# Graph network kernel: four value buffers in the second layer's scatter, counting over seven chunks

**Profiler page.** How to read it: one execution, slowest core, us unless ns; L and a number is a source line. 1 busy time by engine, 2 the same in 40 slices (tenths; PEclk the granted TensorE clock), 3 DMA queues, 4 the chain that set the end, 5 groups by cost and what they waited for, 6 DMA issues and landing times. The chain is left out here.

```text
span 5474.2 us, 101109 instructions
## 1 busy us (share of the span) xinstructions
PE 2516.8 (46%) x20890; PEld 2382.3 (44%) x20890; DVE 3088.5 (56%) x11821; ACT 2030.1 (37%) x6266; POOL 3173.7 (58%) x3164
## 2 busy tenths in 40 slices
PE   2555555555555555431333223233333434556666
PEld 2445555555555555331233223233333434555555
DVE  4785555567777777566775444443244443334445
ACT  1128898875555656653222111111111111111101
POOL 0456666677777777711777554555655556666602
PEclk9777777777777777555555666667667667778868
DMA  4444443444444443113555555556434334555533
GB/s 137 116 124 113 106 103 107 108 116 120 119 119 123 119 120 106 52 49 101 169 179 185 172 176 166 191 165 192 150 110 120 109 114 145 152 161 148 153 103 106
DMA packets 436895, 714.90 MB, mean 131 GB/s; under 512 B 76309, under 2 KB 196241, under 8 KB 436460
## 3 DMA queue, kind: packets, MB, share of 16 engines
q1 hardware_dynamic: 258506, 344.38, 22.5%
q0 software_dynamic: 100480, 208.40, 13.5%
q10 hardware_dynamic: 77522, 157.79, 8.4%
HBM read 432.19 MB, written 280.48 MB: 130 GB/s over the span
## 5 line engine op out<-in xcount | busy, mean ns | idle before, releaser
L1748 POOL DMA_INDIRECT slots<-val,idx x1568 | 1596.6, 1018 | 1045.5 <-ACT val L1710 594.6
L836 POOL DMA_INDIRECT gath<-h_table,stage x1568 | 1517.8, 968 | 609.3 <-issue 452.1
L1710 ACT ACTIVATE val<-ps_val,w_lo 128x128 f32<-128x128 f32 x1568 | 431.8, 379 | 2240.4 <-PE ps_val L1672 2142.2
L1682 PE MATMUL ps_red<-back,hi_src 128*128 128x130 f32 x2108 | 447.3, 395 | 1168.6 <-DVE hi_src L1597 1115.5
L1682 PEld LDWEIGHTS ps_red<-back,hi_src 128*128 128x128 f32 x2108 | 416.0, 300 | 1194.3 <-issue 1193.9
L1231 PE MATMUL ps_w<-spread,gath 128*128 128x128 f32 x3136 | 617.8, 378 | 431.6 <-ACT spread L1153 400.5
L1231 PEld LDWEIGHTS ps_w<-spread,gath 128*128 128x128 f32 x3136 | 577.7, 285 | 453.5 <-issue 451.9
L1217 PE MATMUL ps_pick<-tab,onehot 128*128 128x98 bf16 x9408 | 585.9, 230 | 351.3 <-DVE picked L881 322.6
L1217 PEld LDWEIGHTS ps_pick<-tab,onehot 128*128 128x128 bf16 x9408 | 546.1, 111 | 384.9 <-issue 378.7
L1672 PE MATMUL ps_val<-win,pick 128*128 128x128 f32 x3136 | 478.6, 317 | 398.9 <-DVE pick L1581 341.4
L1672 PEld LDWEIGHTS ps_val<-win,pick 128*128 128x128 f32 x3136 | 455.2, 231 | 414.4 <-issue 411.5
(11 more groups left out here) (276 smaller groups left out, 2778.0 us busy)
## 6 DMA issues: line engine op xcount, KB each, us to landing
slots<-zero_rows ACTq DMA_DIRECT2D x33, 2096.0 KB, 9.4
lo_rows<-lo_src_flat SPq DMA_DIRECT2D x196, 256.0 KB
lo_rows<-lo_dst_flat SPq DMA_DIRECT2D x196, 256.0 KB
drow<-dst_flat SPq DMA_DIRECT2D x196, 256.0 KB
slots<-zero_rows ACTq DMA_DIRECT2D x30, 1310.0 KB
back<-slots SPq DMA_DIRECT2D x100, 393.0 KB, 5.6
back<-slots SPq DMA_DIRECT2D x98, 327.5 KB, 4.3
back<-slots SPq DMA_DIRECT2D x100, 262.0 KB, 8.9
```

The lines of the kernel that those rows point to most:

```text
L836: pool.indirect_dma_start(gath[:, s, j, :], None, h_table, bass.IndirectOffsetOnAxis(ap=stage[s][:, j:j + 1], axis=0)).then_inc(s_gath[s], 16)
L1682: mm = pe.matmul(ps_red[b][:, 0:RS], own[b][:, a, :], back[b][:, a, 0:RS], start=(a == 0), stop=(a == CAPS[r] - 1))
L1710: cp = act.activation(val[:, slot, 0:D], ps_val[q][h][:, j, :], ACT.Copy, scale=w_lo[:, bass.ds((first + i * 2) * GT + h * HG + j, 1), 0])
L1748: pool.indirect_dma_start(slots[p], bass.IndirectOffsetOnAxis(ap=idx[q][:, tile:tile + 1], axis=0), val[:, q * GT + tile, :], None).then_i ...
```

**Timings so far.**

- time, median of 3 runs: 5492.38 us (5485.44 to 5499.7)
- profiled execution: 5476.04 us, span 5474.2 us, granted TensorE clock 0.715
- PE busy: 2516.8 us (46%)
- VectorE (DVE) busy: 3088.5 us (56%)
- ScalarE (ACT) busy: 2030.1 us (37%)
- GpSimd (POOL) busy: 3173.7 us (58%)
- first scatter of the second layer starts: 2587.8 us
- its last scatter starts: 5218.6 us

**Computes.**

```python
def _L0_gnn_ref(x, src, dst, W, a_src, a_dst, bias):
    h = x @ W
    raw = leaky_relu((h @ a_src)[src] + (h @ a_dst)[dst], 0.2)
    exp = jnp.exp(raw - segment_max(raw, dst)[dst])
    alpha = exp / jnp.maximum(segment_sum(exp, dst), 1e-15)[dst]
    return elu(segment_sum(h[src] * alpha[:, None], dst) + bias)

def _L1_gnn_ref(x, row, col, edge_attr, weight, bias):
    alpha = edge_attr * (jnp.concatenate([x[row], x[col]], -1) @ weight)
    sums = segment_sum(alpha, row)
    counts = segment_sum(ones, row)
    return sums / jnp.maximum(counts, 1.0)[:, None] + bias

h = relu(layernorm(x)); x = x + _L0_gnn_ref(h, src, dst, ...)
h = relu(layernorm(x)); x = x + _L1_gnn_ref(h, src, dst, edge_weight1, ...)
return x
```

**Change tried.** The second layer's `val`, `slot_f` and `idx` get four buffers (`QV = 4`) with one semaphore each, and its loops go over four groups instead of two. The tables hold 40, 60, 48, 28, 20 groups instead of 40, 60, 50, 28, 18, and each segment names its own rankings. In the first layer counting goes over seven chunks with 15 bins in each instead of five with 20, so that 28 of the first table's rankings are done in the last two chunks, beside those of the last table. `settle`, which turns ranks into slots for the first and the last table, is called at the end of the first layer; it works out the destination's window (`far`) itself, in three steps more. `own_b` lies in `src_i` now, and clearing `sums` is split between ScalarE and GpSimd. The loops of SyncE and TensorE change in the same way and are left out of the diff.

```diff
@@ -49,36 +49,37 @@
 AW = NP + W
 RW = D + 3
 RS = D + 2
-SCAT = (40, 60, 50, 28, 18)
+SCAT = (40, 60, 48, 28, 20)
 CAPS = (4, 6, 5, 3, 2)
 NR = len(SCAT)
 SA = tuple(sum(SCAT[:r]) for r in range(NR + 1))
 NSG = sum(SCAT)
+QV = 4
 RING1 = 4
 UNIT = 4
-SEGMENTS = ((0, 0, 17, 0, 0, 0), (0, 0, 3, 0, 0, 17),
-            (1, 0, 25, 4, 0, 0), (1, 0, 5, 0, 100, 25),
-            (2, 1, 20, 4, 0, 0), (2, 1, 5, 4, 80, 20),
-            (3, 2, 14, 7, 0, 0), (4, 3, 9, 11, 0, 0), (5, 4, 14, 7, 0, 0))
+SEGMENTS = ((0, 0, 9, 0, 0, 0, ((1, 11),)), (0, 0, 1, 0, 0, 9, ()),
+            (1, 0, 14, 7, 0, 0, ((2, 7),)), (1, 0, 1, 0, 0, 14, ()),
+            (2, 1, 11, 9, 0, 0, ((3, 9),)), (2, 1, 1, 0, 0, 11, ()),
+            (3, 2, 7, 14, 0, 0, ()), (4, 3, 5, 20, 0, 0, ()), (5, 4, 7, 14, 0, 0, ()))
 LAST_SCATTER = 7
-RANK_IN = {0: ((1, 6),), 1: ((2, 4),), 2: ((3, 5),), 3: (), 4: (), 5: ()}
-BLANK_IN = {0: ((1, 32),), 1: ((2, 20), (3, 12), (4, 8)), 2: (), 3: (), 4: ()}
+BLANK_IN = (((1, (16, 16, 16, 16)),), ((2, (12, 12, 12, 0)), (3, (8, 8, 4, 0)), (4, (4, 4, 4, 4))), (), (), ())
 BLANK_L0 = 32
-SLOTS = [32 * 13, 32 * 20, 20 * 30, 12 * 30, 8 * 30]
+SLOTS = [32 * 13, 64 * 10, 36 * 15, 20 * 15, 16 * 15]
 TRASH = max(SLOTS) * P
-ZEROED = 16 * (SCAT[0] // 2 + 3 * (SCAT[1] // 2))
+ZEROED = 16 * (4 * 10 + 10 * 15)
 PADT = E // P
 MAGIC = 1.5 * 2.0 ** 23
-COUNT_CHUNKS = 5
-COUNT_AT = [2 if s < 6 else 1 for s in range(CT // GT)]
+COUNT_CHUNKS = 7
+COUNT_AT = [2 if s < 1 else 1 for s in range(CT // GT)]
 BINS = sum(COUNT_AT) * COUNT_CHUNKS
+SETTLE = 10
 RANKED0 = 6 * NB
-RANKED1 = RANKED0 + 14
-RANKED = 3 * 17 * 6 + 3 * 25 * 4 + 3 * 20 * 5 + 3 * 7
-
-
-def halves(n):
-    return range(0, (n + 1) // 2), range((n + 1) // 2, n)
+RANKED1 = RANKED0 + 2 * SETTLE
+RANKED = 3 * (9 * 11 + 14 * 7 + 11 * 9) + 3 * SETTLE
+
+
+def parts(n, of):
+    return [range(n * q // of, n * (q + 1) // of) for q in range(of)]
 BIG = 1e30
 EPS = 1e-5
 SLOPE = 0.2
@@ -714,22 +715,24 @@
 
             lo, hi = SA[r] * GT, (SA[r] + SCAT[r]) * GT
             cap = float(CAPS[r] * P)
-            here, its_round = place_f[:, lo:hi], running[:, 0:hi - lo]
+            here, its_round, far = place_f[:, lo:hi], running[:, 0:hi - lo], hi_dst[:, lo:hi]
             steps = (
                 lambda: dve.scalar_tensor_tensor(its_round, bins[:, lo:hi], -cap, here, ALU.mult, ALU.add),
                 lambda: dve.tensor_scalar(its_round, its_round, 1.0 / cap, -0.5 / cap - 0.5, ALU.mult, ALU.add),
                 lambda: dve.tensor_scalar(its_round, its_round, MAGIC, None, ALU.add),
                 lambda: dve.tensor_scalar(its_round, its_round, -MAGIC, None, ALU.add),
-                lambda: dve.scalar_tensor_tensor(hi_dst[:, lo:hi], its_round, passes_col[:], neg_dl[:, lo:hi],
-                                                 ALU.mult, ALU.add),
+                lambda: dve.tensor_scalar(far, neg_dl[:, lo:hi], -1.0 / W, 0.5 / W - 0.5, ALU.mult, ALU.add),
+                lambda: dve.tensor_scalar(far, far, MAGIC, None, ALU.add),
+                lambda: dve.tensor_scalar(far, far, -MAGIC, None, ALU.add),
+                lambda: dve.scalar_tensor_tensor(far, its_round, passes_col[:], far, ALU.mult, ALU.add),
                 lambda: dve.scalar_tensor_tensor(here, its_round, -cap, here, ALU.mult, ALU.add),
                 lambda: dve.tensor_scalar(here, here, con[:, C_PART:C_PART + 1], -1.0 - TRASH, ALU.subtract, ALU.add))
             for n, step in enumerate(steps):
                 step().then_inc(s_rank, 1)
                 hold(dve, s_rank, at + (n + 1))
 
-        def blank(eng, r, i, each, semaphore):
-            eng.dma_start(slots[r][bass.ds(i * (each * P), each * P), :].rearrange(
+        def blank(eng, r, at, each, semaphore):
+            eng.dma_start(slots[r][bass.ds(at * P, each * P), :].rearrange(
                 "(p u a) c -> p u (a c)", p=P, a=UNIT),
                 zero_rows[:, :].unsqueeze(1).broadcast_to([P, each // UNIT, UNIT * RW])).then_inc(semaphore, 16)
@@ -1108,15 +1111,24 @@
                     chunk(add=c + COUNT_CHUNKS, norm=c + (COUNT_CHUNKS + 1), look=c + (COUNT_CHUNKS + 2),
                           between=lambda s: rank_bin(dve, 0, c * CG + s, s_rank, (c * CG + s) * 3))
 
-                def last_table(half):
+                def last_ranks(half):
                     def some(s):
-                        for n in range(s * 7 // 2, (s + 1) * 7 // 2):
-                            n += half * NB // 2
-                            rank_bin(dve, NR - 1, n, s_rank, (NB + n) * 3)
+                        n = (NCH - 2 - COUNT_CHUNKS + half) * CG + s
+                        done = half * (NB // 2)
+                        rank_bin(dve, 0, n, s_rank, (n + (done + s * 7 // 2)) * 3)
+                        for m in range(s * 7 // 2, (s + 1) * 7 // 2):
+                            rank_bin(dve, NR - 1, done + m, s_rank, (n + 1 + done + m) * 3)
                     return some
 
-                chunk(add=NCH - 2, norm=NCH - 1, between=last_table(0))
-                chunk(add=NCH - 1, between=last_table(1))
+                chunk(add=NCH - 2, norm=NCH - 1, between=last_ranks(0))
+                chunk(add=NCH - 1, between=last_ranks(1))
+                settle(dve, 0, RANKED0)
+                settle(dve, NR - 1, RANKED0 + SETTLE)
+                first(dve.memset(hi_dst[E % P:P, PADT:PADT + 1], 0.0))
+                dve.memset(hi_dst[:, PADT + 1:T], 0.0)
+                dve.memset(place_f[E % P:P, PADT:PADT + 1], float(P))
+                for t in range(PADT + 1, T):
+                    dve.memset(place_f[:, t:t + 1], float(P * (t - PADT + 1)))
 
             @block.scalar
             def _(act):
...
@@ -1421,13 +1433,13 @@
         win = [sb(st, f"win{q}", [P, D]) for q in range(2)]
         drow = [sb(st, f"drow{q}", [P, GT * P], I16) for q in range(2)]
         pick = sb(st, "pick", [P, 2, GT * P])
-        val = sb(st, "val", [P, 2 * GT, RW])
-        idx = [sb(st, f"idx{q}", [P, GT], I32) for q in range(2)]
-        slot_f = [sb(st, f"slot_f{q}", [P, GT]) for q in range(2)]
+        val = sb(st, "val", [P, QV * GT, RW])
+        idx = [sb(st, f"idx{q}", [P, GT], I32) for q in range(QV)]
+        slot_f = [sb(st, f"slot_f{q}", [P, GT]) for q in range(QV)]
         CAP = max(CAPS)
         back = [sb(st, f"back{b}", [P, CAP, RW]) for b in range(RING1)]
         own_a = hi_src[:, 0:2 * CAP * P].rearrange("p (b t s) -> p b t s", b=2, s=P)
-        own_b = sb(st, "own_b", [P, 2, CAP, P])
+        own_b = src_i[:, 0:2 * CAP * P].bitcast(F32).rearrange("p (b t s) -> p b t s", b=2, s=P)
         own = [own_a[:, 0], own_a[:, 1], own_b[:, 0], own_b[:, 1]]
         trash_f = sb(st, "trash_f", [P, 1])
         trash_i = sb(st, "trash_i", [P, 4], I32)
...
@@ -1549,21 +1561,9 @@
             @block.vector
             def _(dve):
                 link = Chain(dve, "edge_chain")
-                link(dve.tensor_scalar(far[:], neg_dl[:], -1.0, None, ALU.mult))
-                link(dve.tensor_copy(far_i[:], far[:]))
-                link(dve.tensor_scalar(far_i[:], far_i[:], 7, None, ALU.arith_shift_right))
-                link(dve.tensor_copy(far[:], far_i[:]))
-                settle(dve, 0, RANKED0)
-                settle(dve, NR - 1, RANKED0 + 7)
-                dve.memset(key[E % P:P, PADT:PADT + 1], 0.0)
-                dve.memset(key[:, PADT + 1:T], 0.0)
-                dve.memset(place_f[E % P:P, PADT:PADT + 1], float(P))
-                for t in range(PADT + 1, T):
-                    dve.memset(place_f[:, t:t + 1], float(P * (t - PADT + 1)))
                 dve.memset(nothing[:], 0.0)
                 dve.memset(val[:, :, D:D + 1], 1.0)
                 dve.memset(turn_col[:], 0.0)
-                dve.memset(sums[:], 0.0)
                 dve.tensor_scalar(trash_f[:], con[:, C_PART:C_PART + 1], float(TRASH), None, ALU.add)
                 for n in range(4):
                     dve.tensor_scalar(trash_i[:, n:n + 1], con[:, C_PART:C_PART + 1],
@@ -1572,22 +1572,21 @@
                 dve.sem_inc(s_reda, RING1)
 
                 def group_masks(turn, first, i):
-                    n = turn * (NSG // 2) + first // 2 + i
-                    q = first % 2
+                    n = turn * (NSG // 2) + i * 2 + first // 2
+                    q, v = first % 2, first % QV
                     g = n * 2 + q
-                    at = first + i * 2
+                    at = first + i * QV
                     hold(dve, s_drow[q], n * 16 + 16)
                     hold(dve, s_valp[1], g + 1)
                     dve.tensor_scalar(pick[:, q, :], drow[q][:], part_now[:, bass.ds(at, 1)], None,
                                       ALU.is_equal).then_inc(s_pick, 1)
-                    for h in range(2):
-                        hold(dve, s_scat[q][h], (first // 2 + i) * (16 * HG) + 16)
+                    hold(dve, s_scat[v], i * (16 * GT) + (first // QV * (16 * GT) + 16))
                     cols = bass.ds(at * GT, GT)
```

(84 more changed lines are left out.)

15 lines of the change are left out of this document (7 added, 8 removed).

**After the run.** Faster: a run takes 8.6% less time than it did.

The changed kernel took 5021.76 us (median of 4 runs, 5017.6 to 5027.34) against 5496.04 us for the kernel before, measured beside it: a ratio of 0.9139, 95% interval 0.912 to 0.9158. That is 474 us less. 4940 us was forecast, with a range of 4850 to 5080 us.

The account below looks back on a forecast made before the run. Bounds: in the second layer GpSimd's scatters, in a loop closed by their landings; in the first, ScalarE's counting. Sum: 5492 - 470 - 75 + 25 - 15 = 4957, taken as 4940 us, range 4850 to 5080.

Parts of the forecast that it names:

- The main cause: Second layer: GpSimd waits 595 us for copies because buffers wait for scatters to land; four buffers remove this wait.
- The forecast's rival: Second layer: DMA traffic, not buffers, sets the pace; groups take as long as now, about 5530 us; chance of slower 0.02.
- floor of about 2040 us: Second layer, 196 groups: scatter work plus about 0.3 us idle behind each scatter stays, against 2642 us now.
- slower scatters: Second layer: the same bytes in less time slow some scatters; 130 us kept for this and pipeline drains together.
- drained pipelines at the turns of stages: Second layer: five turns of stage drain a pipeline each; shares the 130 us kept above the floor.
- Counting over seven chunks: First layer: 15 bins a chunk instead of 20 cut ScalarE by at least 13.5 us a chunk; 75 us off.
- The late rankings: First layer, last two chunks: 28 first-table rankings move where VectorE has less room; about 25 us back.
- the start of the second layer and the settling: Second layer's start sheds whole-width conversions and a long memset, part returning in the first layer; 15 us off.

**Why the prediction was right, and where its terms were off.**

**The main cause.** The forecast said that VectorE and ScalarE waited for a pair of buffers until its scatters had landed, that GpSimd then waited for them, and that four buffers would take this wait away. That is what happened. The time from the first to the last scatter fell from 2630.8 to 2202.2 us, and with the buffers alone put back to two, everything else as changed, it was 2621.3 us and the kernel took 5435.36 us instead of 5021.76. GpSimd's wait for copied values is 595 us in the kernel before, 532 us with two buffers in the new loops, and 84 us with four. The forecast's rival, that DMA traffic sets the pace, would have left the groups as slow as before; in the second stage they went from 14.7 to 11.0 us.

**The size of it.** 470 us was forecast for the scatters and 428.6 us came. The forecast took a floor of about 2040 us (1597 us of scatters and 0.3 us behind each) and kept 130 us for slower scatters and for drained pipelines at the turns of stages. The measured 2202.2 us is 162 us over that floor, and its parts are: scatters of 1.052 us in the mean instead of 1.018, 53 us more than before; 84 us in gaps longer than 0.6 us; and 20 us more in the short gaps, which come to 470 us instead of about 450. Of the 84 us, 40 us are four gaps of 9 to 12 us, one group behind each turn of stage, and 44 us are 22 short gaps in the third stage, of 0.8 to 3.4 us, nearly all at the starts of groups. These short ones were not forecast. The trace has GpSimd waiting for copied values at nearly all of them; what holds the copies was not tried. A further 11 us of the miss is the starting point: the forecast took 2642 us for a stretch that is 2630.8 us long.

**The reason given for slower scatters was wrong.** The forecast said that squeezing the same bytes into less time would slow some scatters. With most of the clearing moved out of the second layer, the DMA share of its second stage fell from 0.75 to 0.57 and its scatters took 1.06 us instead of 1.05.
```profile
3703.30 0.96 DVE L1596 TENSOR_TENSOR hi_src<-tags,back 128x768 f32<-128x768 f32 x1 [0.46 <-DVE place_f L710]
3703.45 1.66 POOL L1752 DMA_INDIRECT slots<-val,idx  x1 [0.30 <-issue]
...
3705.41 0.97 POOL L1752 DMA_INDIRECT slots<-val,idx  x1 [0.30 <-issue]
```

The first row is a mask for the sum by source. It ends at 3704.26 us, and the scatter that started inside it ends at 3705.11 us. VectorE's additions into `sums`, which have one operand in PSUM, hold none: the 85 scatters beside which VectorE ran only these took 0.966 us. With one more mask a group, 60 of the 64 scatters that started with over 0.19 us left of the added mask ended 0.84 us behind it. The mean over all scatters was 1.047 us even so: more of them were held, 488, but for less, 112 us in all.

The Trainium skill, "SBUF — State Buffer", section "SBUF: two separate sides", says that engine ports and DMA ports are disjoint. It says that a GpSimd op and a VectorE instruction in a 2-port mode, or with two SBUF inputs against a GpSimd op that reads SBUF, exclude each other for the whole instruction. While a 2-port one runs, by the same section, GpSimd can't write a DMA's descriptors. The traces are in line with both: the scatters' length didn't follow the DMA share (0.75 or 0.57), and a scatter is held until a VectorE instruction has ended. The `pick` mask, which has one SBUF input, holds scatters as the masks with two do (53 of 58 ended 0.84 us behind it), so the number of inputs alone doesn't decide; in which mode it ran, no run shows.

**The pace now.** GpSimd's own instructions set it: 1568 scatters at 1.052 us and 0.3 us between them are about 2120 of the 2202 us. Adding 125 us of VectorE work lengthened the kernel by 6 us, within what these runs can tell.

**Counting over seven chunks.** The forecast took 75 us off, since counting chunks took 158 us where gathers allow 141 us. That was right: 78.5 us went over the first twelve chunks, and the counting chunks take 142.4 us. The 141 us is a mean that includes the shorter last-but-one chunk (129.8 us); the full chunks took 143.2 us before.

**The late rankings: the mis-sized term.** The forecast gave back 25 us for 28 rankings of the first table in the last two chunks, on the view that VectorE has less room there, but some. It has none. With counting put back to five chunks those two took 133.0 and 114.2 us; with the rankings they take 162.6 and 144.2 us. That is 59.6 us, 2.1 us a ranking, which is their whole length: 0.30 + 0.88 + 0.52 us of instructions and the waits between them. In the last chunk VectorE counts as busy for 76 us of 128, which looks like room. But 30 us of the rest stand ahead of the windows' additions, where without the late rankings it is 31 us, and what is left are the short waits between dependent instructions. The timeline there, kernel after, shows one ranking behind the other; the only long gap in it stands ahead of a window's addition.

```profile
2353.43 0.55 DVE L707 TENSOR_TENSOR_SCAN running<-member,first_at 128x160 f32<-128x160 int16 x1
2354.13 0.34 DVE L710 COPY_PREDICATED place_f<-member,running 128x160 f32<-128x160 int16 x1
2356.08 0.29 DVE L900 TENSOR_TENSOR agg<-agg,ps_w 128x128 f32 x1 [1.61 <-issue]
2356.37 0.30 DVE L704 TENSOR_SCALAR member<-bins,con 128x320 int16<-128x320 bf16 x1
2356.82 0.88 DVE L707 TENSOR_TENSOR_SCAN running<-member,first_at 128x320 f32<-128x320 int16 x1
2357.85 0.52 DVE L710 COPY_PREDICATED place_f<-member,running 128x320 f32<-128x320 int16 x1
2358.52 0.26 DVE L704 TENSOR_SCALAR member<-bins,con 128x160 int16<-128x160 bf16 x1
```

So the whole counting part is worth 17 us (5039.05 us without it, 5021.76 with it), not 50 us.

**The 82 us in all.** The kernel is 82 us slower than the 4940 us forecast. 17 us of that is that 4940 us was named, without a reason, where the sum had come to 4957. In what is left the scatters' 41 us and this term's 35 us are the two large misses, and smaller differences, some the other way, bring them down to 65 us.

**The rest.** 15 us were forecast for the start of the second layer and the settling, 11.4 us came. The tail behind the last scatter is 10.5 us shorter, which was not forecast and was luck for the sum. It is as short with two buffers (5433.5 - 5189.2 = 244.3 us), so it doesn't come from the buffers; the new segments are the likely cause, but were not tried apart.

**What to carry to other kernels.**

When a producer waits for its own stores to land before it can refill a buffer, look at the consumer's idle time more than at the producer's wait. Two more buffers took GpSimd's wait for values from 532 to 84 us and VectorE's wait for landings from 804 to 252 us, and what is left of VectorE's wait costs little, since GpSimd has filled buffers meanwhile. Ahead of moving work to "where the engine is less busy", sum that engine's instructions and the gaps between its dependent ones in the stretch that receives them: the 28 rankings cost their full 2.1 us each, because the last two chunks were VectorE's already. And once one engine's instructions run back to back, the floor is its count times its step (1568 x 1.27 us here), which more buffers don't lower; there, look at what the other engines are running when each of its instructions starts.

**What the runs showed of the hardware.**

- A scatter takes 0.966 us of GpSimd if VectorE runs nothing meanwhile (353 of them, none over 0.98 us). One that starts with over 0.19 us left of a VectorE mask, scan or predicated copy took 1.255 us (402 of them), and most ended 0.84, 0.78 or 0.81 us behind that instruction. Additions with an operand in PSUM held none. The DMA share, 0.75 or 0.57, made no difference.
- Clearing DMAs issued in a row from ScalarE hold it; three took 23.5 us. With five of them instead of one at the start of a chunk, ScalarE's next instruction came up to 27 us late, 155.9 us over six chunks, and the seven counting chunks took (1491.4 - 381.4)/7 = 158.6 us each instead of 142.4 us. Clearing the later four tables in the first layer, where the DMA share was about 0.4 to 0.5, put the second layer's first scatter 174 us back.
- A turn of stage, at which SyncE has to see all scatters landed before it reads a table back, costs GpSimd 9 to 12 us with four buffers, one group behind the turn.
